# Row products as one turned product and four transposes in a graph network of several stages on one core

## The diff under test

`rows_out` is gone. A row product is now one product of 512 columns with the weight as the stationary operand, whose result stays turned; ScalarE adds the bias (and applies the relu and the batch norm's scale) while it moves the result out of PSUM; four transposes turn it back. The first stage keeps y itself (the second product) in HBM, by a new ScalarE copy, and VectorE takes the moments from that copy. Where y comes from HBM, ScalarE applies scale, bias and relu to it in place, and only the transposes are left for TensorE. In the edge step TensorE turns the next tile's source rows earlier, and ScalarE's order is another. The folding of the batch norm works on columns of one element, so `norm_bias`, `bias3` and `w2n` are gone.

```diff
-            def rows_out(dest, lhs, w, bias, p):
-
-                if bias is not None:
-                    mm(dest[0:p, :], pick3[:, 0:p], bias[:, :], start=True, stop=False, skip_group_check=True)
+            def turn_back(dest, cols, p):
                 for j in range(4):
-                    ins = mm(dest[0:p, j * P:(j + 1) * P], lhs[:, j * p:(j + 1) * p], w[:, :], start=bias is None,
-                             stop=True, skip_group_check=True)
+                    ins = pe.transpose(dest[0:p, j * P:(j + 1) * P], cols[:, j * p:(j + 1) * p], ident[:, :])
                 return ins
...
# the first stage, ScalarE
                     if n >= SU:
                         act.wait_ge(st_y, n - SU + 1)
-                        act.wait_ge(hid_out[u], 16 * hidden_before(n, u))
                     act.activation(aT[u][:, 0:w], bank[2 * u + 1][:, 0:w], ACT.Relu, bias=b1c[:, 0:1],
                                    scale=1.0 if kind == "sum" else eps1[:, 0:1]).then_inc(st_relu, 1)
                 for u, (kind, g) in enumerate(group):
                     n, w = stat_no(r, u), 4 * stat_rows(kind, g)
+                    act.wait_ge(st_y, n + 1)
+                    if n >= SU:
+                        act.wait_ge(st_done, n - SU + 1)
+                        act.wait_ge(y_out[u], 16 * kept_before(n, u))
+                    act.activation(y_kept[u][:, 0:w], bank[2 * u][:, 0:w], ACT.Copy).then_inc(st_kept, 1)
...
# the edge steps, ScalarE
+            src_copy(0)
+            dst_rows_normal(0)
             for g in range(GE):
                 d, s = 2 * g, 2 * g + 1
-                u = s % U
-                act.wait_ge(src_turned, g + 1)
-                act.activation(xT[u][:, :], bank[2 * u][:, :], ACT.Copy).then_inc(src_copied, 1)
+                v = s % U
+                act.wait_ge(src_hid, g + 1)
+                act.activation(aT[v][:, :], bank[2 * v + 1][:, :], ACT.Relu, bias=b1c[:, 0:1],
+                               scale=eps1[:, 0:1]).then_inc(src_relu, 1)
+                if g + 1 < GE:
+                    src_copy(g + 1)
+                act.wait_ge(src_y, g + 1)
+                normal(xT[v][:, :], bank[2 * v][:, :]).then_inc(src_normal, 1)
                 root_std("edge", "var_ready", "std_ready", d // U, [(d % U, P)], 0)
-                act.wait_ge(src_hid, g + 1)
-                act.activation(aT[u][:, :], bank[2 * u + 1][:, :], ACT.Relu, bias=b1c[:, 0:1],
-                               scale=eps1[:, 0:1]).then_inc(src_relu, 1)
-                root_std("edge", "var_ready", "std_ready", s // U, [(u, P)], 0)
+                if g + 1 < GE:
+                    dst_rows_normal(g + 1)
+                root_std("edge", "var_ready", "std_ready", s // U, [(v, P)], 0)
...
# the edge steps, TensorE
             for g in range(GE):
...
-                turn(bank[2 * v], xr[v], P).then_inc(src_turned, 1)
-                pe.wait_ge(S[f"loaded{u}"], at(f"loaded{u}", "edge", 32 * (i + 1)))
-                rows_out(bank[2 * u], aT[u], w2n, bias3[0], P).then_inc(S["y_ready"], 1)
+                pe.wait_ge(dst_normal, g + 1)
+                pe.wait_ge(S["v_ready"], free("v_ready", "edge", i, u))
+                turn_back(bank[2 * u], aT[u], P).then_inc(S["y_ready"], 1)
                 pe.wait_ge(src_copied, g + 1)
...
                 mm(bank[2 * v + 1][:, :], w1[:, :], xT[v][:, :], start=True, stop=True).then_inc(src_hid, 1)
+                if g + 1 < GE:
+                    turn_src(g + 1)
                 pe.wait_ge(src_relu, g + 1)
-                rows_out(bank[2 * v], aT[v], w2n, bias3[0], P).then_inc(S["y_ready"], 1)
+                mm(bank[2 * v][:, :], w2[:, :], aT[v][:, :], start=True, stop=True).then_inc(src_y, 1)
+                pe.wait_ge(src_normal, g + 1)
+                turn_back(bank[2 * v], xT[v], P).then_inc(S["y_ready"], 1)
...
# y of a node tile, and the last root product
             def dense_y(stage, i, us):
                 for u, p in us:
-                    pe.wait_ge(S[f"loaded{u}"], at(f"loaded{u}", stage, 32 * (i + 1)))
-                    pe.wait_ge(S["v2_ready"], free("v2_ready", stage, i, u))
-                    rows_out(bank[2 * u], aT[u] if stage == "dense" else hid_mix[u], w2n, bias3[0], p).then_inc(S["y_ready"], 1)
+                    pe.wait_ge(S["y_relu"], nth("y_relu", stage, i, u))
+                    turn_back(bank[2 * u], aT[u] if stage == "dense" else y_mix[u], p).then_inc(S["y_ready"], 1)
...
-                    rows_out(bank[2 * u], xT[u], root[2], bias3[3], p).then_inc(S["r2_ready"], 1)
+                    mm(bank[2 * u][:, 0:4 * p], root[2][:, :], xT[u][:, 0:4 * p], start=True, stop=True).then_inc(S["r2_made"], 1)
+
+            def root_2_rows(stage, i, us):
+                for u, p in us:
+                    pe.wait_ge(S["r2_copied"], nth("r2_copied", stage, i, u))
+                    turn_back(bank[2 * u + 1], xT[u], p).then_inc(S["r2_ready"], 1)
```

More of the change, by code:

```diff
@@ L193, in build @@
         rootb = [sb(f"rootb{l}", [P, 1]) for l in range(L)]
[L194 to L197, removed]
+        col_v = sb("col_v", [P, 3])
         srci = sb("srci", [P, TE], I32)
@@ L250, in build @@
         lnb2 = sb("lnb2", [P, U * T])
-        moment_rhs = sb("moment_rhs", [P, 2, D])
-        st_rhs = [moment_rhs[:, k, :] for k in range(2)]
         counted = sb("counted", [P, 2, 3])
@@ L292, in build @@
         rec_in = [agg[:, h * QUART * WD:(h + 1) * QUART * WD] for h in (0, 1, 2, 0)]
-        hid_mix = [xr[2], xr[3]]
+        y_mix = [xr[2], xr[3]]
+        y_kept = [vr[0], vr[1], vr[3]]
         x_in = xr + orow
@@ L321, in build @@
         per_group = {
+            "y_relu": ["dense"],
             "y_ready": ["edge", "dense"],
@@ L327, in build @@
             "x1_turned": ["dense"], "x1_copied": ["dense"], "r0_ready": ["dense"], "r0_relu": ["dense"],
-            "r1_ready": ["dense"], "r1_relu": ["dense"], "r2_ready": ["dense"],
+            "r1_ready": ["dense"], "r1_relu": ["dense"],
+            "r2_made": ["dense"], "r2_copied": ["dense"], "r2_ready": ["dense"],
             "v2_ready": ["dense"], "v2_stats": ["dense"], "out_ready": ["dense"],
@@ L394, in build @@
         st_mask, st_x0 = sem("count_masked"), sem("count_x0")
-        st_turned, st_copied, st_hid, st_relu, st_y, st_done = (
-            sem("count_" + k) for k in ("turned", "copied", "hid", "relu", "y", "done"))
+        st_turned, st_copied, st_hid, st_relu, st_y, st_kept, st_done = (
+            sem("count_" + k) for k in ("turned", "copied", "hid", "relu", "y", "kept", "done"))
         hot_made, hot_used = sem("hot_made"), sem("hot_used")
         tab_out, looked = sem("table_stored"), sem("table_read")
-        hid_out = [sem(f"hidden_stored{u}") for u in range(SU)]
-        src_turned, src_copied, src_hid, src_relu = (sem("src_" + k) for k in ("turned", "copied", "hidden", "relu"))
+        y_out = [sem(f"y_stored{u}") for u in range(SU)]
+        src_turned, src_copied, src_hid, src_relu, src_y, src_normal = (
+            sem("src_" + k) for k in ("turned", "copied", "hidden", "relu", "y", "normal"))
+        dst_normal = sem("dst_normal")
         wide_ready = sem("wide_filled")
@@ L414, in build @@
         base_out = [sem(f"base_out{h}") for h in range(2)]
-        pre_turned, pre_copied, pre_rows = (sem("pre_" + k) for k in ("turned", "copied", "rows"))
+        pre_turned, pre_copied, pre_made, pre_biased, pre_rows = (
+            sem("pre_" + k) for k in ("turned", "copied", "made", "biased", "rows"))
         next_w = sem("next_weights")
@@ L446, in stat_rows, with kept_before @@
             return REST if (kind, g) == ("node", GD - 1) else P
-        def hidden_before(n, u):
+        def kept_before(n, u):
             return sum(1 for m in range(u, n, SU) if COUNTED[m][0] != "base")
-        HID_STORES = [hidden_before(len(COUNTED), u) for u in range(SU)]
+        Y_STORES = [kept_before(len(COUNTED), u) for u in range(SU)]
         def hot_tiles(r):
@@ L479, in _ @@
             dve.memset(const[:, 0:1], EPS / 4)
[L480 to L487, removed]
+            step(dve.memset(const[:, 1:2], EPS), "consts")
             hotv = hot.rearrange("p (r t) -> p r t", t=TE)
@@ L521, in _ @@
             dve.wait_ge(s_fill, 5)
+            step(dve.tensor_copy(fold2[:, :, :], fold[:, :].unsqueeze(1).to_broadcast([P, 2, D])))
             dve.wait_ge(s_idx, 16 * 7)
@@ L618, in _ @@
             step(dve.tensor_copy(rel_tab[:, :], bank[1][0:1, 0:TS]), "sorted")
[L620 to L631, removed]
             dve.wait_ge(s_wts, WTS)
-            for k in range(L):
-                norm_bias(1 + k, row_v[:, 3 + k, :])
             step(ts(eps1[:, :], eps1[:, :], 1.0, None, ALU.add), "eps")
@@ L757, in _ @@
             step(tt(counted[:, :, :], counted[:, :, :], share[:, :, :], ALU.mult))
[L758 to L761, removed]
+            step(dve.tensor_reduce(total[:, :], counted[:, :, :], AX.X, ALU.add), "moments")
             dve.wait_ge(s_pe, 6)
```

(102 more changed lines are left out.)

36 lines of the change are left out of this document (18 added, 18 removed).

## The computation

```python
neigh = segment_sum(h[src], dst, N_NODES)
y = relu(((1 + eps) * h + neigh) @ W1 + b1) @ W2 + b2
y = relu((y - mean(y)) * rsqrt(var(y) + BN_EPS) * gamma + beta)     # over the nodes
x = layernorm(h + (h + y))
# three times, relu behind the first two:
#   x <- (mean over neighbours of one relation, times w_rel of that relation) + x @ w_root + b
out = layernorm(x + L1_gnn(x))
```

## Where the time went without the edit

| what | value |
|---|---|
| time, median of 3 runs | 4355.83 us (4349.17 to 4360.96) |
| the profiled execution: its own time, its span | 4357.95 us, 4356.2 us |
| mean granted TensorE clock | 0.655 of full speed |
| busy: TensorE, VectorE, ScalarE, GpSimd | 1988.1, 1875.3, 674.8, 2414.8 us |
| the chain that ended last | another core or an unknown queue 28%, issue 21%, TensorE 20%, VectorE 19%, GpSimd 5%, ScalarE 4% |

### Its profile

How to read it: one execution, slowest core, us unless ns; L and a number is a source line. 1 busy time by engine, 2 the same in 40 slices (tenths; PEclk the granted TensorE clock), 3 DMA queues, 4 the chain that set the end, 5 groups by cost and what they waited for, 6 DMA issues and landing times.

```text
span 4356.2 us, 33453 instructions
## 1 busy us (share of the span) xinstructions
PE 1988.1 (46%) x7516; PEld 1363.8 (31%) x7615; DVE 1875.3 (43%) x6697; ACT 674.8 (15%) x1283; POOL 2414.8 (55%) x2387
## 2 busy tenths in 40 slices
PE   0216986422455435666443365662435667344100
PEld 0003433200233323445333244552333455233100
DVE  8203663410366644333355433344552334355632
ACT  0002332200111111222111122220111111011000
POOL 8771045677056632555466455546646664655477
PEclk9657997655666656665677655566775666676555
DMA  4223454211133333332322122232221222111110
GB/s 138 66 67 100 159 161 129 73 29 29 59 96 108 105 123 130 89 92 87 86 71 76 49 89 83 91 95 76 69 64 56 73 78 73 43 48 50 50 45 25
DMA packets 277882, 351.68 MB, mean 81 GB/s; under 512 B 115423, under 2 KB 124862, under 8 KB 277054
## 3 DMA queue, kind: packets, MB, share of 16 engines
q1 hardware_dynamic: 153906, 211.73, 15.1%
q10 hardware_dynamic: 48524, 88.23, 6.0%
q0 software_dynamic: 75264, 49.58, 5.6%
HBM read 216.89 MB, written 153.90 MB: 85 GB/s over the span
## 4 chain that ended last, share of the span: by engine, by line
another core or an unknown queue 28%; issue 21%; PE 20%; DVE 19%; POOL 5%; ACT 4%; DMA 1%; ACTq 1%; POOLq 0%; SPq 0%; DVEq 0%
POOL out_dram L1380 5%; PE bank L1775 4%; PE bank L1613 4%; DVE st L792 3%; PE bank L1633 3%; PE bank L1644 2%; DVE vr L958 2%; PE bank L1605 2%; PE bank L1638 2%; DVE vr L817 1%; DVE vr L833 1%; PE bank L1705 1%; PE bank L1700 1%; DVE vr L820 1%
## 5 line engine op out<-in xcount | busy, mean ns | idle before, releaser
L1353 POOL DMA_INDIRECT wide<-dst_rows,lidx x744 | 759.5, 1021 | 596.5 <-DMA wide<-slot_rows 326.3
L1365 POOL DMA_INDIRECT gath<-msg_rows,addr_i x600 | 609.3, 1015 | 443.3 <-issue 213.0
L1301 POOL DMA_INDIRECT gath<-in_x_dram,srci x200 | 194.5, 973 | 341.9 <-DVE agg L679 279.3
L1705 PE MATMUL bank<-aT,root 128*128 128x512 f32 (+1 forms) x196 | 140.8, 814 | 429.2 <-ACT aT L1514 291.6
L1317 POOL DMA_INDIRECT slot_rows<-wide,addr_i x200 | 206.5, 1033 | 216.7 <-DVE wide L848 160.3
L942 DVE TENSOR_TENSOR ring_d<-bank,inv 128x256 f32<-128x256 f32 x186 | 78.2, 424 | 575.6 <-remote 315.2
L668 DVE BATCH_NORM_STATS2 ybn<-bank 128x6 f32<-128x512 f32 x148 | 102.8, 697 | 517.6 <-issue 277.8
L1775 PE MATMUL bank<-rel_w,aT 65*128 x744 | 233.4, 412 | 151.3 <-ACT xT L1485 129.1
L1380 POOL DMA_INDIRECT out_dram<-vr,last_i x200 | 206.7, 1033 | 124.9 <-DVE vr L820 64.2
L1301 POOL DMA_INDIRECT gath<-in_x_dram,dclamp x200 | 227.0, 1135 | 66.8 <-issue 60.7
L1633 PE MATMUL bank<-xT,w 128*128 128x512 f32 (+1 forms) x296 | 184.3, 758 | 173.6 <-issue 142.7
(11 more groups left out here) (270 smaller groups left out, 4249.8 us busy)
## 6 DMA issues: line engine op xcount, KB each, us to landing
xr<-in_x_dram SPq DMA_DIRECT2D x101, 256.0 KB
node_hid<-aT ACTq DMA_DIRECT2D x97, 256.0 KB
wide<-slot_rows SPq DMA_DIRECT2D x93, 256.0 KB
msg_rows<-ring_d SPq DMA_DIRECT2D x93, 256.0 KB
xr<-node_hid SPq DMA_DIRECT2D x87, 256.0 KB
out_dram<-orow SPq DMA_DIRECT2D x87, 256.0 KB
slot_rows<-ring_s ACTq DMA_DIRECT2D x62, 256.0 KB
dst_rows<-agg SPq DMA_DIRECT2D x50, 256.0 KB
```

What stands on the lines that cost most here:

```text
L1301: pool.indirect_dma_start(out=gath[b][:, k * D:(k + 1) * D], out_offset=None, in_=x[:, :], in_offset=bass.IndirectOffsetOnAxis(ap=index[:, ...
L1353: pool.indirect_dma_start(out=wide_flat[b][:, k * D:(k + 1) * D], out_offset=None, in_=dst_rows[l][:, :], in_offset=bass.IndirectOffsetOnA ...
L1365: pool.indirect_dma_start(out=gath[b][:, k * D:(k + 1) * D], out_offset=None, in_=msg_rows[:, :], in_offset=bass.IndirectOffsetOnAxis(ap=a ...
L1705: mm(bank[2 * u + 1][:, 0:4 * p], root[1][:, :], aT[u][:, 0:4 * p], start=True, stop=True).then_inc(S["r1_ready"], 1)
```

## Timing with the edit

New time over old: 1.0412, so slower.

The changed kernel takes 4542.49 us (median; 4520.97 to 4560.07), the kernel before 4357.81 us in the same comparison. The ratio is 1.0412 with a 95% interval of 1.0382 to 1.0441: 185 us slower, where 4243 us and faster had been forecast.

A forecast was written before the change was run, and what follows sets the result against it. In the edge steps GpSimd was to become the bound, at 10.4 us a step. The sum was 4356 - 50 (edge steps) - 60 (mix steps) - 8 (folding) + 5 (activations) = 4243 us, range 4130 to 4320 us.

The forecast's parts named there:

- Mix steps: Slot and sum steps: TensorE's part ahead of the next slot load about 1 us shorter; 0.7 us for each of 87 steps, 60 us.
- Extra activations in the first stage and the dense tiles: First stage and eleven dense tiles: the added activations cost perhaps 5 us.
- Edge steps: Edge steps: source tile prepared during the layer norm before; GpSimd bounds at 10.4 us, 25 steps save at most 57, counted 50.
- Shorter folding of the batch norm: Batch norm folding and bias preparation: shorter, perhaps 8 us saved.
- The strongest other way, 4410 us: Handover lengthens each mix step 1 us (+87), y's copy delays early moment rounds (+25), outweighing 58 us; slower: chance 0.10.

## Afterwards

### Why the prediction was wrong

**The main cause.** The change made the kernel 185 us slower because of where two pieces of sequencer work stand in program order, not because of the arithmetic. (An engine's sequencer takes its instructions in order, waits, reads registers and starts DMAs.) With ScalarE's DMA triggers of a moment round (three tiles through both products) moved behind the next round's copies the kernel took 4468.5 us instead of 4542.5 (-74). With the reads of the next step's table values moved ahead of TensorE's wait for ScalarE's last root product it took 4410.0 us (-132). With both it took 4339.3 us, 0.4% faster than before (ratio 0.9964, interval 0.9945 to 0.9983). All the new activations, copies and handovers are still in that kernel. It is still 96 us above the forecast of 4243 us, so the two orders explain the loss and not the missing gain.

**The step that failed.** The sum counted the durations of instructions that the change adds and removes. It didn't ask, for each new wait, what the same engine has behind it in program order.

- *Mix steps (48 over slots, 39 over sums, each with one node tile), forecast -60 us (0.7 us for each of 87), because TensorE's part ahead of the next slot load gets shorter.* In the slot steps that part got longer: they went from 1229 to 1360 us. The last root product now waits for an activation. Eight table reads of TensorE's sequencer, 0.30 us each and about 2.9 us in all, stood behind that wait instead of under queued products. Moving them gave back 121 us of slot steps, 2.7 us for each of 45 step intervals. This is the larger part of the loss. With both orders mended the slot steps took 1224 us, 5 us less than before. With the last root product put back as four row products they took 1209 us, 15 to 30 us less than in the two traces with the reads moved (1224 and 1239), or 0.3 to 0.7 us a step: the handover itself costs no more than the 0.8 us that it was priced at. The sum steps, where no table reads stand, did gain: 64 us in the trace of after, and 37 to 44 in the traces with one or both orders mended or the last root put back.
- *Extra activations in the first stage and the dense tiles, forecast +5 us.* The moments took 91 us more. The copy of y costs 0.60 us, and even that is hidden: with the triggers moved a round takes 10.05 us, as before. What cost was that the triggers for six DMAs, 2.9 us on ScalarE's queue, came between that last copy and the next round's first. TensorE had been busy for 159.86 of the 160 us from 420 to 580 us and now waited 2.2 us in every round; an average over a longer stretch (busy 381.62 of 506 us) had not shown that. With the triggers moved the moments in all still took 1197 us, 16 more than before, behind the early rounds; no run took these apart.
- *Edge steps, forecast -50 us.* They gave 8 in the trace of after and nothing on the whole: in five traces with these edge steps they took 297 to 310 us from first to last, before 305. VectorE's wait of 3.41 us for the source's row product did shrink, from 85 to 24 us in the stage (to 5 us with the source rows loaded four steps ahead, and the steps were no shorter), and VectorE can run a step in the 9.3 us that were worked out: nine steps in a row took 9.1 to 9.7 us when GpSimd paused between its groups. But GpSimd didn't keep the 10.4 us that were taken as its bound. From first to last scatter the stage went from 314 to 308 us; a group followed the last in 10.4 us at best and in 12.5 us on average. Once the scatters follow each other without the pause, VectorE's own instructions start late (25 waits of over 1 us in this stage, 40 us; none before), and GpSimd then runs dry.
- *Shorter folding of the batch norm, forecast -8 us.* From the last moment to the first edge row it went from 29.5 to 23.2 us, which is 6 of the 8.
- *The strongest other way, 4410 us.* It named both right places, the handover of the last root product and the copy of y, but at 1 us a mix step and 25 us, and it was given 0.10. The runs price the table reads at about 2.7 us a slot step and the triggers at 3.6 us a round (13.65 less 10.05).

**A second cost of the wait in the rounds.** Rounds of after last 14.2 us, or 12.5 in about one of four. The difference is the clock: behind a wait of 2.2 us the same six products took 4.54 us in one round and 2.84 in another. Busy time by stretch for these two sets of products in after (columns: length, then busy time of TensorE, its weight loads, VectorE, ScalarE and GpSimd, the granted clock, DMA share, GB/s):

```profile
508.20:512.20 4.00, 4.00 (x6) 1.72 (x7) 0.00 (x0) 1.99 (x4) 0.00 (x0) 0.57 0.49 188
...
522.30:525.00 2.70, 2.63 (x6) 1.16 (x7) 0.07 (x1) 2.38 (x5) 0.00 (x0) 1.00 0.76 282
```

0.57 is near the lower level of 1.2 GHz, 1.00 is 2.4 GHz. Before, and with the triggers moved, TensorE had no such wait and the clock from 420 to 580 us was 1.00. So a wait of 2.2 us cost 2.4 or 4.1 us of a round (12.5 or 14.2 less 10.1).

The Trainium skill (DMA: Bandwidth & Descriptors, "Issuing engines are not separate DMA queues") says that starting DMAs on several engines saves only the time on the sequencer that it takes to start one, usually small beside the transfer. That time is what this trace shows on the path: 2.9 us for six.

**What stays open.** Why VectorE starts late on its own results when scatters follow each other isn't settled; the pause shows that the two go together. In the slot steps of both kernels ScalarE too starts late on TensorE's results (in after its activation for the last root product had idled 15.55 us, for a releaser that the profile doesn't know). In after 31 of the 44 starts of this activation came 6 to 12 us after the product's end, and 30 of the 31 came 1.6 to 2.5 us after the last gather of a run of GpSimd's; before, 15 of 18 such late starts, of another activation, came 1.8 to 2.3 us after one. So these late starts end with GpSimd's runs as well. That is seen in the traces and not tested: no run here changed the gathers.

### What to carry to other kernels

When a change gives an engine a new wait, list what its sequencer has to do right behind that wait (register reads, DMA triggers), and put that work ahead of the wait or under work that is already queued. Price a handover by the whole program order on both engines up to the next thing that a third engine waits for, not by the durations of the instructions. Where an engine is busy for all of a stretch, even a short wait there is lost in full, and TensorE can lose clock on top.

### What the runs showed of the hardware

- A wait in TensorE's program order holds up its sequencer's register reads too: eight reads of 0.30 us started at 3647.1, with the first product behind the wait, though nothing they read depended on it.
- With GpSimd's scatters 1.29 us apart and no pause, a VectorE instruction that needs only VectorE's own result started up to 6.57 us late (with the source rows loaded four steps ahead); with a pause of 2.0 us or more after eight scatters, one such wait of over 1 us was left in the stage.
- The Trainium skill (SBUF — State Buffer, "Who interferes with whom") describes an exclusive lock between VectorE and GpSimd, held for one instruction. The trace isn't explained by one such lock: the wait of 6.57 us spans five scatters of 0.98 us with 0.30 us between them.
